# Attention output turned by four transposes, divided per query and turned back; expert tiles written out with the expert number loaded early

## The chip, the cores and the metric

The kernel runs on one core of a Trainium2 chip. The core has a matrix engine (TensorE, PE in the rows; PEld is its weight load), VectorE (DVE), ScalarE (ACT), GpSimd (POOL) and an engine that issues most DMAs (SyncE, SP). The metric is the device time of one execution in microseconds (us), the median of several runs.

## What is computed

A gated cross-attention and a mixture of eight experts, for 32 batches of 100 queries of 128 channels. Each batch has 1444 context rows; 16 heads of 8 channels; each token goes to its best two experts.

```
x = x + tanh(g_xattn) * xattn(layernorm(x), ctx, Wq, Wkv, Wo)
      Q = x Wq^T; K, V = ctx Wkv^T
      O = softmax(Q K^T * SCALE) V        # per head; O: 100 queries x 128
      return O Wo^T
x = x + tanh(g_ffn) * ffn(layernorm(x), wqkv, w1, w2)
      logits per expert from a small attention; the two best, softmax of them
      per token and chosen expert: (silu(x w1_a^T) * (x w1_g^T)) w2^T * score, summed
```

## The kernel before

All engines run programs of their own and meet at semaphores. The attention is a loop over 32 batches `i`, each of 12 steps `m`, all written out in straight line. In a step PE makes two units `u` of transposed scores in bf16 (`scores`, L1383), ACT takes their exponentials (`exps`, L779, one instruction of 800 columns each), and PE multiplies those of the step before with V (`product`, L1397). V carries columns of ones, so the sums of the exponentials, the denominators, come out of the same product.

Between them stands work for other batches. A table `PLAN` gives it by batch, step and place: `a` is after the first unit of scores, `b` after the second, `c` after the products. A piece of it, a use, takes one bank of PSUM (two for `k` and `v`) from a ring of three banks, 4 to 6, in the order of the program. PE, before it writes a bank, waits in `freed` until the use that held it was read out. The uses: `s` is a piece of the raw scores of the next batch (`make_scores`, L1286), of which DVE takes the maximum (L926), 39 to a batch; `k` and `v` project context rows (L1264, L1275); `m` turns the maxima; `o` and `y` finish the attention of the batch before; `n`, `r`, `c` route its tokens. Each engine goes through the same table, in its own order: ACT does both exponentials of a step first, and then its part of the uses of that step.

The end of one batch's attention, in step 1 to 3 of the next batch:

- ACT copies the product from PSUM to `o_sum` (`copy_o`, L740, step 0). In it head pairs and halves are spread over 128 partitions and four groups of 100 query columns; numerators and denominators stand on different partitions.
- `o`, step 1, place b: `gather` (L1299) multiplies `o_sum` with two tables of ones and zeros, `pden` and `pnum`, four matmuls of 100 columns each in float32. Each runs as two passes, so there are 16 in the rows. The bank then holds each channel's denominator and numerator, channels on the partitions.
- DVE, `divide`: a reciprocal of 128x100 (L951) and a product of 128x100 (L955) to `o_norm`, which frees the bank.
- `y`, step 3, place b: `make_y` (L1305) multiplies with Wo, and DVE adds the result to `xs` (L961) and takes statistics (L906).

After the last batch the same uses stand in `TAIL`, among the routing of the last tokens. Tokens are then sorted by expert in DRAM, and 57 tiles of 128 rows go through their experts, in a pipeline over tiles `s`. SP loads a tile (L538), PE turns it (`turn_x`, L1434), ACT copies it (L830), PE makes the hidden layer (L1448, two matmuls of 352 columns, four passes), ACT takes silu (L846), DVE the product (L1220), PE turns that in three pieces (L1466), ACT copies (L851, L853), PE makes the output of the tile before last (L1457, three matmuls, six passes), DVE scales it (L1225), POOL scatters it to DRAM (L581). In PE's order a step is: turn_x(s+1), hidden(s), output(s-2), turn hidden(s-1).

`tiles` (L435 on) runs this: tiles 0 to 3 written out, then a loop of 13 rounds of four tiles, whose tile numbers, semaphore counts and addresses are computed in registers, then the last tile. `expert` (L1427) reads the number of a tile's expert from `table` into a register, just ahead of hidden(s); the registers are not kept from round to round, so the first two tiles of a round read that of tile s-2 again.

Of the kernel before, what the change touches and what calls it, by code (L numbers as in the profile page):

```python
# [34 lines left out]
ALU = mybir.AluOpType  # L35
# [37 lines left out]
PEEL = 4  # L73
SLOTS = 4
assert (TILES - 1 - PEEL) % SLOTS == 0
# [23 lines left out]
def schedule():  # L99
# [62 lines left out]
TAIL = [("o", B - 1, 0), ("c", A_LAST, 0), ("y", B - 1, 0), ("n", LAST, 0), ("r", LAST, 0), ("c", LAST, 0)]  # L162
# [45 lines left out]
def build(nc, x, ctx_t, g_x, g_f, wq_t, wk_t, wv_t, wo_t, wr_t, w1_t, w2_t,  # L208
          ident, head_mask, pick_num, pick_den, rank, pack, out):
    with ExitStack() as stack:  # L210
# [26 lines left out]
        den_inv = sb("den_inv", [128, NQ])  # L237
# [9 lines left out]
        pnum = sb("pnum", [128, 4, 128])  # L247
        pden = sb("pden", [128, 4, 128])
# [107 lines left out]
        inv_ready = sem("inv_ready")  # L356
        on_ready = sem("on_ready")
# [42 lines left out]
        def freed(eng, kind, b, n):  # L400
# [9 lines left out]
            elif kind == "o":  # L410
                eng.wait_ge(on_ready, b + 1)
# [21 lines left out]
        def tiles(eng, body, lag=0):  # L433

            values = {}
            for s in range(PEEL):
                body(s, s // SLOTS, s % SLOTS, s, values)
            with eng.Fori(0, (TILES - 1 - PEEL) // SLOTS) as it:  # L440
                values = {}
                for s in range(PEEL, PEEL + SLOTS):
                    body(it * SLOTS + s, it + s // SLOTS, s % SLOTS, s, values)
            values = {}
            for s in range(TILES - 1, TILES + lag):
                body(s, s // SLOTS, s % SLOTS, s, values)
# [3 lines left out]
        def _(sp):  # L450
# [14 lines left out]
            for dst, src in ((hmask[:], head_mask), (wv[0:L, :], wv_t), (wv[L:2 * L, :], wv_t), (wo[:], wo_t),  # L465
                             (wr[:], wr_t), (rnk[:], rank), (pnum[:], pick_num), (pden[:], pick_den),
                             (packed[:], pack)):
                sp.dma_start(dst, src).then_inc(const_in, DMA)
# [3 lines left out]

            def held(value):

                return value if isinstance(value, int) else sp.snap(sp.to_reg(value))
# [54 lines left out]
            def load_tile(s, turn, slot, step, values):  # L530
                row = sp.value_load(table[0:1, 0, bass.ds(s, 1)], min_val=0,
                                    max_val=E * REGION + (SPARE - 1) * 128)
                if not isinstance(s, int) or s >= SLOTS:
                    past = s - (SLOTS - 1)
                    past = past if isinstance(past, int) else sp.snap(sp.to_reg(past))
                    sp.wait_ge(t_x_turned, past)
                    sp.wait_ge(t_dest_ready, past)
                sp.dma_start(t_row[:, slot, :], rows_d[bass.ds(row, 128), :]).then_inc(t_row_in[slot], DMA)  # L538

            tiles(sp, load_tile)  # L540
# [16 lines left out]
        def _(pool):  # L557
# [55 lines left out]
            pool.wait_ge(const_in, DMA * 11)  # L613
# [33 lines left out]
            put = pool.alloc_register("put")  # L647
            pool.reg_mov(put, PEEL + 1)

            def put_tile(s, turn, slot, step, values):  # L650
                if isinstance(s, int):
                    pool.wait_ge(t_y_ready, s + 1)
                else:
                    pool.wait_ge(t_y_ready, put)
                    pool.reg_add(put, put, 1)
                scatter(y_d, t_dest[:, slot:slot + 1], t_y[:, slot, :], t_y_out[slot])

            tiles(pool, put_tile)


        @block.scalar
        def _(act):
# [68 lines left out]
            act.wait_ge(const_in, DMA * 11)  # L731
# [4 lines left out]
            def copy_o(b):  # L736
# [3 lines left out]
                act.activation(o_sum[:], ps[:, OB, 0:4 * NQ], ACT.Copy).then_inc(o_copied, 1)  # L740

# [41 lines left out]
            for i in range(B):  # L783
                for m in range(KT):
# [7 lines left out]
                    for pos in "abc":  # L792
                        for kind, b, n in PLAN.get((i, m, pos), ()):
# [3 lines left out]
                            elif kind == "v":  # L797
                                take_v(b, n)
                            elif kind == "n":
# [14 lines left out]
            for kind, b, n in TAIL:  # L814
                if kind == "n":
# [721 lines left out]
```

## Time and profile before

| | us |
|---|---|
| median of 3 runs | 1462.69 (1460.97 to 1465.61) |
| the profiled execution | 1461.5 |
| its span, first to last instruction | 1459.0 |
| PE busy | 1299.4 (89%) |
| DVE busy | 1028.3 (70%) |
| ACT busy | 855.8 (59%) |
| POOL busy | 573.7 (39%) |

The span covers the start (normalised x, Q and the first raw scores), the attention from about 95 to 1229 us, routing and sorting to about 1274 us, the expert tiles to about 1430 us, and adding up to the end. 2.5 us of the profiled execution lie outside its span. Matmuls overlap: the time between the starts of two of them is what the first one holds PE; the duration of one also has its run through the array.

### The profile page before, as it was taken

The page shows a single profiled execution, that of the slowest core. Times are in us where ns is not written, and L with a number is a line of the kernel's source. Part 1 is how long each engine was busy: PE and PEld are TensorE (multiplying, and loading weights), DVE is VectorE, ACT ScalarE, POOL GpSimd, SP SyncE. Part 2 cuts the span into 40 slices and gives each one's busy share as a digit, 9 for nine tenths or more (in the row PEclk, how much of TensorE's full clock was granted, in tenths as well). Part 3 has the DMA queues.
Part 4 walks back from the last instruction along what each step waited for, and adds up shares of the span by engine and source line. Part 5 has one row for each costly group of instructions (what it writes and reads, how often), then busy time and mean ns, then how long its engine had stood idle before and what let it go on. Part 6 is the DMA issues. An engine that isn't in the chain of part 4 may idle for free.

```text
span 1459.0 us, 34795 instructions
## 1 busy us (share of the span) xinstructions
PE 1299.4 (89%) x13120; PEld 792.2 (54%) x13121; DVE 1028.3 (70%) x2250; ACT 855.8 (59%) x1421; POOL 573.7 (39%) x576
## 2 busy tenths in 40 slices
PE   2789999999999999999999999999999997099991
PEld 1235656555655565556556555655566565067771
DVE  6967777787778787877787878777877764333333
ACT  2246667566767675667666666665767565044440
POOL 6044443333544254335343543254326303523331
PEclk9769999999999999999999999999999999599996
DMA  5446665656666666665666666666666554111115
GB/s 118 49 63 86 81 77 77 77 77 77 88 77 77 77 89 77 77 77 89 77 77 77 89 77 77 77 88 77 77 77 89 76 67 148 45 46 49 51 47 144
DMA packets 94802, 114.63 MB, mean 79 GB/s; under 512 B 38420, under 2 KB 63636, under 8 KB 94530
## 3 DMA queue, kind: packets, MB, share of 16 engines
q1 hardware_dynamic: 89250, 104.49, 51.4%
q0 software_dynamic: 5408, 8.15, 2.4%
q8 instruction: 99, 1.62, 0.6%
q14 instruction: 45, 0.37, 0.1%
HBM read 26.09 MB, written 10.30 MB: 25 GB/s over the span
## 4 chain that ended last, share of the span: by engine, by line
PE 74%; DVE 14%; issue 5%; DMA 2%; POOL 2%; ACT 2%; SPq 1%; DVEq 0%; ACTq 0%; POOLq 0%
PE ps L1397 18%; PE ps L1286 17%; PE ps L1383 17%; DVE maxes L926 6%; PE ps L1448 5%; PE ps L1275 4%; PE ps L1299 4%; PE ps L1264 4%; DVE choice L1019 2%; POOL sorted_rows L581 2%; PE ps L1457 1%; DVE v_ones L1220 1%; DVE xn L893 1%; SPq L545 1%; ACT v_ones L846 1%
## 5 line engine op out<-in xcount | busy, mean ns | idle before, releaser
L926 DVE TENSOR_REDUCE maxes<-ps 128x1 f32<-128x482 f32 (+3 forms) x1248 | 748.7, 648 | 170.6 <-PE ps L1286 166.3
L779 ACT ACTIVATE probs<-ps 128x800 f32<-128x800 f32 (+1 forms) x768 | 613.9, 839 | 261.2 <-PE ps L1383 255.8
L1286 PE MATMUL ps<-k_hi,q_block 128*128 128x482 bf16 (+3 forms) x1248 | 412.2, 384 | 28.3 <-DVE maxes L926 25.8
L1383 PE MATMUL ps<-q_stack,k_stack 98*128 98x200 bf16 (+1 forms) x3072 | 363.3, 252 | 1.7 <-ACT probs L779 1.5
L1397 PE MATMUL ps<-probs,v_ones 128*32 128x200 f32 x6144 | 348.1, 343 | 4.5 <-issue 4.5
L1383 PEld LDWEIGHTS ps<-q_stack,k_stack 98*128 98x128 bf16 (+1 forms) x3072 | 271.7, 102 | 97.3 <-issue 44.2
L605 POOL TENSOR_TENSOR k_mid<-k_full,k_hi 128x361 bf16<-128x361 f32 x128 | 113.1, 883 | 509.6 <-ACT k_hi L705 498.3
L1397 PEld LDWEIGHTS ps<-probs,v_ones 128*32 128x32 f32 x6144 | 161.7, 109 | 160.1 <-issue 73.2
L1286 PEld LDWEIGHTS ps<-k_hi,q_block 128*128 128x128 bf16 (+1 forms) x1248 | 111.0, 100 | 178.3 <-DVE maxes L926 102.0
L610 POOL TENSOR_TENSOR k_lo<-k_rest,k_mid 128x361 bf16<-128x361 f32 x128 | 112.5, 879 | 10.1
L607 POOL TENSOR_TENSOR k_rest<-k_full,k_hi 128x361 f32<-128x361 f32 x128 | 112.2, 876 | 0.0
L594 POOL TENSOR_TENSOR q_block<-q_part,hmask 128x1600 bf16<-128x1600 bf16 x32 | 92.0, 2875 | 37.9 <-PE ps L1286 37.8
L696 ACT ACTIVATE k_full<-ps 128x722 f32<-128x722 f32 (+1 forms) x84 | 50.7, 628 | 79.5 <-PE ps L1264 55.3
L581 POOL DMA_INDIRECT expert_out<-v_ones,t_dest x57 | 55.2, 968 | 106.1 <-DVE v_ones L1225 102.5
L581 POOL DMA_INDIRECT sorted_rows<-choice,place x64 | 64.0, 1000 | 75.0 <-DVE place L1130 48.5
L718 ACT ACTIVATE v_ones<-ps 128x256 f32<-128x256 f32 (+1 forms) x128 | 50.0, 434 | 71.7 <-PE ps L1275 71.7
L1448 PE MATMUL ps<-k_stack,v_ones 128*128 x228 | 83.3, 489 | 7.8 <-DVE v_ones L1220 5.1
L1220 DVE TENSOR_TENSOR v_ones<-v_ones,ps 128x352 f32<-128x352 f32 x57 | 29.7, 521 | 62.8 <-ACT v_ones L846 62.8
L1264 PE MATMUL ps<-ctx,wk 64*128 64x361 f32 x256 | 58.9, 531 | 16.2 <-DMA ctx<-in_ctx_t 7.5
L1275 PE MATMUL ps<-wv,ctx 64*128 64x128 f32 (+1 forms) x768 | 61.7, 293 | 3.5 <-DVE maxes L926 1.8
L1275 PEld LDWEIGHTS ps<-wv,ctx 64*128 64x128 f32 (+1 forms) x768 | 48.1, 184 | 24.5 <-DVE maxes L926 18.8
L846 ACT ACTIVATE v_ones<-ps 128x352 f32<-128x352 f32 x57 | 26.4, 463 | 53.4 <-PE ps L1448 53.4
(143 smaller groups left out, 966.6 us busy)
## 6 DMA issues: line engine op xcount, KB each, us to landing
k_stack<-k_hi SPq DMA_DIRECT2D x96, 361.0 KB, 8.7
k_stack<-k_mid SPq DMA_DIRECT2D x64, 361.0 KB, 14.9
ctx<-in_ctx_t SPq DMA_DIRECT2D x64, 180.5 KB, 3.3
k_stack<-k_lo SPq DMA_DIRECT2D x32, 361.0 KB, 17.2
q_stack<-q_part SPq DMA_DIRECT2D x384, 12.5 KB
v_ones<-sorted_rows SPq DMA_DIRECT2D x57, 65.0 KB, 1.8
k_stack<-expert_out SPq DMA_DIRECT2D x16, 200.0 KB
k_stack<-in_w_t SPq DMA_DIRECT2D x1, 2816.0 KB, 9.5
```

The lines of the kernel that those rows point to most:

```text
L581: pool.indirect_dma_start(dst, bass.IndirectOffsetOnAxis(ap=where, axis=0), src, None) \
L605: pool.tensor_tensor(k_mid[:, par, of], k_full[:, of], k_hi[:, par, of], ALU.subtract) \
L607: pool.tensor_tensor(k_rest[:, of], k_full[:, of], k_hi[:, par, of], ALU.subtract) \
L610: pool.tensor_tensor(k_lo[:, par, of], k_rest[:, of], k_mid[:, par, of], ALU.subtract) \
L779: act.activation(probs[0:r, u % 4, :].rearrange("p (a n) -> p a n", a=2), ps[0:r, 2 * (u % 2):2 * (u % 2) + 2, 0:CT], ACT.Exp).then_inc(ex ...
L926: dve.tensor_reduce(maxes[0:r, b % 2, t, c:c + 1], ps[0:r, BANKS["s", b, n][0], 0:CH[c]], AX.X, ALU.max).then_inc(sm_taken, 1)
L1264: mm = pe.matmul(ps[:, banks[h], 0:QUARTER], wk[half, :], ctx[half, b % 2, c * QUARTER:(c + 1) * QUARTER], start=True, stop=True)
L1275: mm = pe.matmul(ps[0:r, banks[h], at_:at_ + D], ctx[rows, b % 2, t * 128:t * 128 + r], wv[rows, :], start=True, stop=True)
L1286: pe.matmul(ps[0:r, BANKS["s", b, n][0], 0:CH[c]], rows, k_hi[:, b % 2, CO[c]:CO[c] + CH[c]], start=True, stop=True).then_inc(sm_made, 1)
L1383: mm = pe.matmul(ps[0:r, 2 * (u % 2) + n // 2, (n % 2) * PW:(n % 2 + 1) * PW], k_stack[0:KROWS, i % 2, hp, at_:at_ + r], q_stack[0:KROWS, ...
L1397: mm = pe.matmul(ps[32 * n:32 * n + 32, OB, half * PW:(half + 1) * PW], v_ones[:, i % 2, t, 4 * half + n, :], probs[:, u % 4, n * PW:(n + ...
L1448: mm = pe.matmul(ps[:, 2 * par + n, 0:F], t_x[:, par, :], w1[:, bass.ds(e * (2 * F) + n * F, F)], start=True, stop=True)
```

## The change

Two parts.

1. The end of a batch's attention is done with queries on the partitions. `turn_sums` turns `o_sum` in four transposes of 128x100 to 100x128, in one bank. `divide` then takes reciprocals of 16 denominators per query and multiplies each head's 8 channels with them, in two instructions of 64 columns, to `o_head` in SBUF. A new use `z`, step 2, place a, ahead of that step's `s`, turns `o_head` back by one transpose (`turn_heads`) into a bank of the ring; ACT copies it to `o_norm` (`take_heads`), in the order of its uses, so after both exponentials of step 2. `y` is as before. The tables `pnum` and `pden` and their two loads go.
2. `tiles` is written out for all 57 tiles, with constants in place of registers in every engine's waits and addresses. PE reads the expert's number of tile s+1 right after hidden(s), ahead of output(s-2), and keeps it until output(s+1).

```diff
         if i >= 1:
             put(i, 1, "b", ("o", i - 1, 0))
+            put(i, 2, "a", ("z", i - 1, 0))
             put(i, 3, "b", ("y", i - 1, 0))
...
-TAIL = [("o", B - 1, 0), ("c", A_LAST, 0), ("y", B - 1, 0), ...
+TAIL = [("o", B - 1, 0), ("c", A_LAST, 0), ("z", B - 1, 0), ("y", B - 1, 0), ...
...
             elif kind == "o":
+                eng.wait_ge(oh_ready, b + 1)
+            elif kind == "z":
                 eng.wait_ge(on_ready, b + 1)
...
-        def tiles(eng, body, lag=0):
...
-            with eng.Fori(0, (TILES - 1 - PEEL) // SLOTS) as it:
...
+        def tiles(body, lag=0):
+            for s in range(TILES + lag):
+                body(s, s // SLOTS, s % SLOTS)
...
+            def take_heads(b):
+                act.wait_ge(oh_turned, b + 1)
+                if b >= 1:
+                    act.wait_ge(y_made, b)
+                act.activation(o_norm[:], ps[:, BANKS["z", b, 0][0], 0:NQ], ACT.Copy).then_inc(on_ready, 1)
...
             def divide(b):
-                bank = BANKS["o", b, 0][0]
+                bank = ps[0:NQ, BANKS["o", b, 0][0], :].rearrange("q (a u n c) -> q a u n c", a=2, u=2, n=4)
+                to = o_head[:].rearrange("q (a n u d) -> q a u n d", a=2, n=4, u=2)
+                inv = den_inv[:].rearrange("q (a u) n -> q a u n", a=2)
                 dve.wait_ge(nd_made, b + 1)
-                dve.reciprocal(den_inv[:], ps[:, bank, 0:NQ]).then_inc(inv_ready, 1)
+                dve.reciprocal(inv, bank[:, :, :, :, 2 * HD]).then_inc(inv_ready, 1)
                 dve.wait_ge(inv_ready, b + 1)
                 if b >= 1:
-                    dve.wait_ge(y_made, b)
-                dve.tensor_tensor(o_norm[:], ps[:, bank, 128:128 + NQ], den_inv[:], ALU.mult).then_inc(on_ready, 1)
+                    dve.wait_ge(oh_turned, b)
+                for u in (0, 1):
+                    last = dve.tensor_tensor(to[:, :, u], bank[:, :, u, :, u * HD:(u + 1) * HD],
+                                             inv[:, :, u].unsqueeze(3).to_broadcast([NQ, 2, 4, HD]), ALU.mult)
+                last.then_inc(oh_ready, 1)
...
-            def gather(b):
-                bank = BANKS["o", b, 0][0]
+            def turn_sums(b):
                 pe.wait_ge(o_copied, b + 1)
-                for pick_, at_ in ((pden, 0), (pnum, 128)):
-                    for n in range(4):
-                        mm = pe.matmul(ps[:, bank, at_:at_ + NQ], pick_[:, n, :], o_sum[:, n * NQ:(n + 1) * NQ],
-                                       start=(n == 0), stop=(n == 3))
+                for n in range(4):
+                    mm = pe.transpose(ps[0:NQ, BANKS["o", b, 0][0], n * 128:(n + 1) * 128],
+                                      o_sum[:, n * NQ:(n + 1) * NQ], idn[:])
                 mm.then_inc(nd_made, 1)
+            def turn_heads(b):
+                pe.wait_ge(oh_ready, b + 1)
+                pe.transpose(ps[:, BANKS["z", b, 0][0], 0:NQ], o_head[:], idn[0:NQ, 0:NQ]).then_inc(oh_turned, 1)
...
-                if not isinstance(s, int) or s < TILES:
-                    e = expert(values, s, step)
+                if s < TILES:
+                    e = experts[s]
                     pe.wait_ge(t_x_ready, s + 1)
...
                     mm.then_inc(t_h_made, 1)
-                if not isinstance(s, int) or s >= 2:
-                    e = expert(values, s - 2, step - 2)
+                    if s + 1 < TILES:
+                        load_expert(s + 1)
+                if s >= 2:
+                    e = experts.pop(s - 2)
```

## Rows read from the trace of the kernel before

**Rows 1.** The page: busy time by engine; the chain that ended last, by engine.

```profile
PE 1299.4 (89%) x13120; PEld 792.2 (54%) x13121; DVE 1028.3 (70%) x2250; ACT 855.8 (59%) x1421; POOL 573.7 (39%) x576
...
PE 74%; DVE 14%; issue 5%; DMA 2%; POOL 2%; ACT 2%; SPq 1%; DVEq 0%; ACTq 0%; POOLq 0%
```

**Rows 2.** Chain of waits, 668 to 677 us (start, us, what, how many).

```profile
670.05 1.79 PE ps L1299 x16
...
674.52 0.82 PE ps L1397 x16
675.34 0.86 PE ps L1264 x4
```

**Rows 3.** Timeline, same stretch: start, us, engine, line, tiles, count [idle before].

```profile
671.68 0.37 PE L1286 MATMUL ps<-k_hi,q_block 128*128 128x482 bf16 x1
671.88 0.78 DVE L951 RECIPROCAL den_inv<-ps 128x100 f32<-128x100 f32 x1 [1.09 <-PE ps L1299]
...
673.01 0.51 PE L1383 MATMUL ps<-q_stack,k_stack 98*128 98x200 bf16 x4
...
673.55 1.57 ACT L779 ACTIVATE probs<-ps 128x800 f32<-128x800 f32 x2 [2.62 <-PE ps L1383]
...
674.14 0.10 PEld L1286 LDWEIGHTS ps<-k_hi,q_block 128*128 128x128 bf16 x1 [0.23 <-DVE maxes L926]
```

**Rows 4.** Groups by line and shape: count, busy us, mean ns, idle before.

```profile
L1466 PE MATMUL ps<-idn,v_ones 128*128 128x128 f32 x114 | 22.1, 274 | 0.0
...
L955 DVE TENSOR_TENSOR o_norm<-ps,den_inv 128x100 f32<-128x100 f32 x32 | 8.4, 262 | 1.1
...
L1076 DVE RECIPROCAL route<-route 100x32 f32<-100x32 f32 x7 | 2.4, 342 | 0.0
...
L1102 DVE RECIPROCAL pick<-pick 100x4 f32<-100x4 f32 x7 | 1.2, 167 | 0.0
...
L747 ACT ACTIVATE x_turned<-ps 128x100 f32<-128x100 f32 x1 | 0.3, 253 | 14.5 <-PE ps L1311 14.5
```

**Rows 5.** Timeline of PE in the expert tiles that are written out.

```profile
1281.71 1.35 PE L1448 MATMUL ps<-k_stack,v_ones 128*128 x4
...
1283.57 0.49 PE L1466 MATMUL ps<-idn,v_ones 128*128 128x128 f32 x3
...
1284.01 1.35 PE L1448 MATMUL ps<-k_stack,v_ones 128*128 x4
1285.19 0.83 PE L1457 MATMUL ps<-k_stack,v_ones 128*128 x6
1285.86 0.49 PE L1466 MATMUL ps<-idn,v_ones 128*128 128x128 f32 x3
1286.19 0.27 PE L1434 MATMUL ps<-idn,v_ones 128*128 128x128 f32 x1
```

**Rows 6.** Stretch of the 13 rounds: us, busy us (instructions) by engine, granted clock, DMA.

```profile
1286.51:1423.04 136.53, 129.22 (x728) 97.21 (x728) 52.12 (x209) 60.93 (x208) 50.32 (x52) 1.00 0.17 49
```

**Rows 7.** Waits in that stretch: us in total, times, longest.

```profile
DVE t_gate L1210 <- DMA expert_out<-v_ones,t_dest: 31.0, 52, 2.1
...
PEld ps L1448 <- issue: 16.6, 40, 0.6
PEld ps L1457 <- issue: 6.5, 26, 0.3
```

**Rows 8.** PE's reads of the expert number: count, ns (min/median/max), first and last start.

```profile
L1427 PEldq FUSED_REGOPS  x163: 46/151/165, 1275.6 to 1424.9; - x163
L1427 PEldq TENSOR_LOAD <-table x85: 297/301/489, 1275.1 to 1424.5; - x85
```

**Rows 9.** Chain of waits in the attention: an idle stretch of PE without a releaser.

```profile
611.59 1.89 issue
```

**Rows 10.** Timeline after the last batch.

```profile
1233.76 0.78 DVE L951 RECIPROCAL den_inv<-ps 128x100 f32<-128x100 f32 x1
...
1234.99 0.20 ACT L762 ACTIVATE spots<-ps 128x32 f32<-128x32 f32 x1 [0.90 <-PE ps L1330]
...
1236.81 0.34 DVE L961 SCALAR_TENSOR_TENSOR xs<-ps,g_tanh,xs 100x128 f32<-100x128 f32 x1
```

**Rows 11.** Timeline of the start: a table's load, and DVE's first instruction behind the tables.

```profile
14.90 0.43 SPq L468 DMA_DIRECT2D pden<-in_pick_den  x1
...
56.18 0.17 DVE L1151 COPY run<-packed 128x8 f32<-128x8 f32 x1
```

More of the change, by code:

```diff
@@ L72 @@
 SPARE = E
-PEEL = 4
 SLOTS = 4
-assert (TILES - 1 - PEEL) % SLOTS == 0
 ROW = D + 2
@@ L528, in _, with load_tile @@
             sp.wait_ge(table_ready, 2)
-            def load_tile(s, turn, slot, step, values):
-                row = sp.value_load(table[0:1, 0, bass.ds(s, 1)], min_val=0,
+            def load_tile(s, turn, slot):
+                row = sp.value_load(table[0:1, 0, s:s + 1], min_val=0,
                                     max_val=E * REGION + (SPARE - 1) * 128)
[L533 to L537, printed above, removed]
+                if s >= SLOTS:
+                    sp.wait_ge(t_x_turned, s - SLOTS + 1)
+                    sp.wait_ge(t_dest_ready, s - SLOTS + 1)
                 sp.dma_start(t_row[:, slot, :], rows_d[bass.ds(row, 128), :]).then_inc(t_row_in[slot], DMA)
-            tiles(sp, load_tile)
+            tiles(load_tile)
             for slot in range(SLOTS):
@@ L645, in _, with put_tile @@
             put_rows(LAST)
[L647 to L655, printed above, removed]
+            def put_tile(s, turn, slot):
+                pool.wait_ge(t_y_ready, s + 1)
                 scatter(y_d, t_dest[:, slot:slot + 1], t_y[:, slot, :], t_y_out[slot])
-            tiles(pool, put_tile)
+            tiles(put_tile)
         @block.scalar
@@ L854, in act_tile @@
                         .then_inc(t_turn_ready, 1)
-            tiles(act, act_tile, lag=1)
+            tiles(act_tile, lag=1)
         @block.vector
@@ L1207, in take_dest @@
                 dve.wait_ge(t_row_in[slot], (turn + 1) * DMA)
-                if not isinstance(s, int) or s >= SLOTS:
+                if s >= SLOTS:
                     dve.wait_ge(t_y_out[slot], turn * DMA)
@@ L1211, in take_dest, with dve_tile @@
                 dve.tensor_copy(t_dest[:, slot:slot + 1], t_row[:, slot, D + 1:D + 2]).then_inc(t_dest_ready, 1)
-            def dve_tile(s, turn, slot, step, values):
+            def dve_tile(s, turn, slot):
                 par = slot % 2
-                if not isinstance(s, int) or s < TILES:
+                if s < TILES:
                     take_dest(s, turn, slot)
                     dve.wait_ge(t_silu_done, s + 1)
-                    if not isinstance(s, int) or s >= 2:
+                    if s >= 2:
                         dve.wait_ge(t_turned, s - 1)
@@ L1221, in dve_tile @@
                         .then_inc(t_hid_ready, 1)
-                if not isinstance(s, int) or s >= 2:
+                if s >= 2:
                     last = (slot + 2) % SLOTS
@@ L1226, in dve_tile @@
                                       ALU.mult).then_inc(t_y_ready, 1)
-            tiles(dve, dve_tile, lag=2)
+            tiles(dve_tile, lag=2)
             for c in range(NCH):
@@ L1346, in make @@
                 elif kind == "o":
-                    gather(b)
+                    turn_sums(b)
+                elif kind == "z":
+                    turn_heads(b)
                 elif kind == "y":
@@ L1422, in _, with load_expert, pe_tile @@
             pe.wait_ge(table_ready, 2)
-            def expert(values, s, key):
-                if key not in values:
-                    values[key] = pe.value_load(table[0:1, 1, bass.ds(s, 1)], min_val=0, max_val=E - 1)
-                return values[key]
+            experts = {}
+            def load_expert(s):
+                experts[s] = pe.value_load(table[0:1, 1, s:s + 1], min_val=0, max_val=E - 1)
+            load_expert(0)
             def turn_x(s, turn, slot):
                 pe.wait_ge(t_row_in[slot], (turn + 1) * DMA)
-                if not isinstance(s, int) or s >= 1:
+                if s >= 1:
                     pe.wait_ge(t_x_ready, s)
                 pe.transpose(ps[:, 6, 0:128], t_row[:, slot, 0:D], idn[:]).then_inc(t_x_turned, 1)
-            def pe_tile(s, turn, slot, step, values):
+            def pe_tile(s, turn, slot):
                 par = slot % 2
-                if isinstance(s, int) and s == 0:
+                if s == 0:
                     turn_x(0, 0, 0)
-                if not isinstance(s, int) or s + 1 < TILES:
+                if s + 1 < TILES:
                     turn_x(s + 1, turn + (slot + 1) // SLOTS, (slot + 1) % SLOTS)
-                if not isinstance(s, int) or s < TILES:
-                    e = expert(values, s, step)
+                if s < TILES:
+                    e = experts[s]
                     pe.wait_ge(t_x_ready, s + 1)
-                    if not isinstance(s, int) or s >= 2:
+                    if s >= 2:
                         pe.wait_ge(t_hid_ready, s - 1)
@@ L1468, in pe_tile @@
                     mm.then_inc(t_turned, 1)
-            tiles(pe, pe_tile, lag=2)
+            tiles(pe_tile, lag=2)
 _OUT = (B, NQ, D)
```

62 lines of the change are left out of this document (26 added, 36 removed).

## The prediction, made before the run

> **What bounds the kernel now.** I read the busy times first, then the chain that ended last, then the two stretches that the change touches. PE is busy 89% of the span and carries 74% of the chain [rows 1], so time is saved where PE issues less, or waits less, and lost where it waits anew. In the attention the chain runs through PE's own matmuls one behind the other [rows 2]; DVE and ACT wait for PE there (ACT 2.62 us ahead of the exponentials of step 2, DVE 1.09 us ahead of its reciprocal [rows 3]). So work taken from DVE or ACT brings nothing there by itself, and a matmul taken from PE counts in full until PE has to wait for something.
>
> In the rounds of the expert tiles, 728 matmul instructions at 14 a tile are 52 tiles in 136.53 us, 2.63 us a tile [rows 6]. The tile that is written out ahead of them takes 1284.01 - 1281.71 = 2.30 us from one hidden layer to the next, and is packed: hidden layer 1285.19 - 1284.01 = 1.18, output 1285.86 - 1285.19 = 0.67, three turns 0.33, turn_x 0.11 up to the next hidden layer (1284.01 - 1283.57 = 0.44 for these four) [rows 5]. So a round's tile has 0.33 us more than PE's work. The waits name it: PE's weight loads ahead of the hidden layer and of the output end on "issue" 66 times, 16.6 + 6.5 us, that is, on nothing but PE's own instruction stream [rows 7]. In that stream stand register sums and the reads of the expert number, 85 reads of 0.30 us for 57 tiles [rows 8].
>
> **Part 2, the expert tiles (cost first, as it is the surer).** Written out, the four tiles at the front already run at 2.30 with their read right ahead of the hidden layer. I take 2.30 for the 52 tiles: 52 x 2.30 = 119.6, so 136.5 - 119.6 = **-16.9 us**. It can't go below, as PE is packed at 2.30. Upwards there is the read's new place, ahead of the output: 57 reads of 0.30 and a register sum of 0.15 [rows 8], 0.45 us. It is covered if it is over before the output may start, and that waits for PE to finish the hidden layer, 1.18 us [rows 5]. What is queued behind the read on PE are the output, the turns and the next hidden layer. Bare, it would cost 0.45 a tile against the 0.33 gained, 52 x 0.12 = 6 us more than now. I take zero: 0.45 is well below 1.18. What is late next: DVE waits for the scatter of four tiles before, 31.0 us in 52 waits now [rows 7], 0.6 us a tile. Those waits stand ahead of its product and are hidden, since the product then waits for silu anyway; a period shorter by 0.33 shortens two periods of slack by 0.66, and they may begin to show. PE meets them two tiles later only. I allow 0 to 4 us for that: part 2 is -13 to -17, and -9 if half of it stays.
>
> **Part 1, the matmuls.** `gather` holds PE for 1.79 us in each batch [rows 2], 16 passes of 0.112. Four transposes of the expert tiles (128 rows, 128 columns, float32) take 0.44 from the first one's start to the start of what follows [rows 5]; those of `o_sum` have 100 columns to load and 128 to stream, so I take 0.44 too. That is -1.35 at the scores of step 2. `turn_heads` adds 0.11 ahead of that step's first `s`. Bounds: 0.11 each is the least any row shows; the most is their whole duration, 0.274 [rows 4], as if nothing overlapped. The four in a row start 0.11 apart [rows 5], so I take that.
> The Trainium skill (TensorE: Matmul & The Clock Gate, Part 4: PE-mode transpose) tells of about 275 ns for a transpose inside a kernel. The duration in the trace agrees, the distance of starts doesn't; by 275 ns each the five would come to 1.38 us, an estimate, and only 0.4 us would be won.
>
> **Part 1, the new wait.** I walked the ring through the table with `z` in it. `z` of step 2, then s (place a), s, s (place b): three banks, so the third `s` of step 2 needs `z`'s bank, and PE waits there until ACT has copied it. ACT does that after both exponentials of the step. Before the change [rows 3]: scores of step 2 at 673.01, exponentials 673.55 to 675.12, third `s` at 674.15 (its weight load at 674.14). After, on the same clock: scores at 673.01 - 1.35 = 671.66, exponentials to 675.12 - 1.35 = 673.77. The second exponential still finds its scores done, since `z` delays them by 0.11 and ACT needs some 0.75 for the first. The copy of 128x100 takes 0.25 [rows 4]; ACT's instructions overlap by about 0.11 (two exponentials of 0.84 in 1.57), so it ends at 673.91, and with 0.05 to the wait's end the third `s` starts at 673.96. That is 674.15 - 673.96 = 0.19 us earlier, not 1.35: 1.16 us of the gain turn into a wait. Queued behind it on PE: the products of step 2, `k` and the scores of step 3 (the products at 674.52, `k` at 675.34 [rows 2]); they all move by the same 0.19, and ACT's and DVE's later work with them. In batches where DVE's routing steps now delay `k` a little, that delay falls inside the wait; I take 0.25 as the mean. Thirty batches have scores for another batch in step 2: 30 x 0.25 = -7.5. In the last one there is no `s` behind `z`; the 1.35 less ACT's 0.25 are kept, -1.1. Bounds per batch: with a copy of no length 0.44 gained; with transposes of 0.274 the scores come only 1.79 - 4 x 0.274 = 0.69 earlier, and the third `s` 0.47 later than now.
>
> **Part 1, the rest.** DVE's reciprocal of 128x100 and product, 0.78 + 0.26 [rows 3, 4], become a reciprocal of 16 columns (between 0.17 for 4 and 0.34 for 32 columns [rows 4]: 0.25) and two products of 64 columns of at most 0.26 each. DVE is free for it at 671.88 - 1.09 = 670.79 [rows 3], so it is done by about 671.6, and PE reaches `z` behind its scores at about 672.0. Each 0.1 us beyond that would be a wait of PE at `z`. In the attention it is worth nothing, as PE sets the pace. After the last batch DVE itself is on the path: reciprocal at 1233.76, then product, -0.4. `z`'s turn and copy there must be done before DVE adds `y` at 1236.81; ACT is free from 1235.19 on, and 0.25 + the matmul of `y` (0.43 or less) fit in [rows 10]. The two loads, issued until 15.3 us, are hidden: PE and DVE begin on what waits for the tables at 56 us, behind DVE's own chain [rows 11]. Nothing is gained; without that cover it would be SP's 0.8 us of issue.
>
> **Sum.** -16.9 - 7.5 - 1.1 - 0.4 = -25.9. From the profiled execution's 1461.5 that is 1435.6, rounded to 1436; the median of the runs is 1.2 us above that execution, within their spread.
>
> **The rivals.**
> A (forecast): 1436; with attention -2 to -17 and tiles -13 to -17, 1427 to 1447. Chance 0.72.
> B, the wait at the third `s` costs nothing, because something I did not see held PE there before. Then 1.35 - 0.11 = 1.24 for 31 batches, -38, with the tiles: 1461.5 - 38.4 - 0.4 - 16.9 = 1406. For it: ACT idles 2.62 us there [rows 3]. Against it: that idle time is used up by the earlier scores, and ACT's order puts the copy last. 0.06.
> C, the turns of `o_sum` don't overlap (0.274 each): the third `s` is 0.47 late in 30 batches, +14, and the tiles still give -17: 1458. For it: the first of them waits for ACT's copy of `o_sum`; against it: rows 5. 0.08.
> D, the change doesn't shorten the tiles: the read ahead of the output is bare, or the scatter's landing becomes the bound. 1461.5 - 9 = 1452 with a period as now, 1458 with the read bare. 0.10.
> E, slower: the written-out tiles must be fetched, and PE stops for it. The place is PE's stream in the 52 tiles; the price of a stop 1.89 us, as once in the attention [rows 9]. With one in three tiles, 17 x 1.89 = 32 against the gain of 26: 1468. It decides from 14 stops on. Against it: the attention is written out as well, PE has most of its 13120 matmuls there [rows 1], and "issue" is 5% of the chain. 0.04.
> The Trainium skill (Advanced Engine Details and Errata, ISA Cache) has instructions cached in lines of 256. That speaks for fetches in code without a loop, here some nine for PE, an estimate from 40 instructions a tile; with every one bare at the row's 1.89 it would take back 17 us.
>
> **How the numbers follow.** A measurement tells about 0.3%, 4.4 us, from no change. Faster by more than that are A, B, D without the bare read (0.08) and a quarter of C (turns that overlap in part): 0.88. Within it are the rest of C and D, 0.08. Slower: E, 0.04. The range leaves out B and E and the far end of C: 1424 to 1454.
>
> **What the profile after would show.** Right: hidden layers 2.30 us apart in all tiles, 57 reads of the table, no "issue" ahead of them; in step 1 four transposes in 0.44; in step 2 the third `s` waiting about 1 us for ACT's copy in 30 batches, and step 1 and 2 together 0.2 to 0.3 shorter. Wrong: no such wait at the third `s` (B), turns further apart than 0.11 (C), a period over 2.4 with waits for DVE or the scatter (D), or idle stretches of 1 to 2 us without a releaser in the tiles (E).

## The result, and the profile after

| | before | after |
|---|---|---|
| time, median (range of 4 runs) | 1464.15 us (1460.97 to 1467.06) | 1443.26 us (1439.85 to 1448.66) |
| ratio | | 0.9861, 95% interval 0.9819 to 0.9904 |
| profiled execution, its span | 1461.5 us, 1459.0 us | 1448.66 us, 1446.9 us |
| first scores of batch 0 | 95.86 us | 98.95 us |
| attention, from there to its last scores | 1130.93 us | 1132.72 us |
| from there to the first hidden layer | 49.24 us | 48.98 us |
| first to last hidden layer | 146.96 us | 130.71 us |
| last hidden layer to the end | 36.0 us | 35.5 us |

The change is 20.9 us faster, 1.4%; 25.9 had been forecast. The interval of the ratio stands for 14 to 26.5 us, so the total alone can't say which terms of the forecast held; the stretches have to. The lower five rows are starts read in PE's timeline, each stretch against the same one of before. Their differences are +3.1, +1.8, -0.3, -16.2 and -0.5, in sum -12.1 us, the difference of the two spans; the profiled execution of after is the slowest of its four. So the tiles gave what they should, and start and attention are where the rest stayed.

The page of after: busy time; the group of the `s` matmuls with the idle time ahead of them (compare [rows 1]).

```profile
PE 1262.7 (87%) x12768; PEld 756.9 (52%) x12768; DVE 1021.4 (71%) x2282; ACT 861.4 (60%) x1460; POOL 573.7 (40%) x576
...
L1277 PE MATMUL ps<-k_hi,q_block 128*128 128x482 bf16 (+3 forms) x1248 | 420.3, 388 | 60.1 <-ACT o_norm L724 28.8
```

PE is busy 36.7 us less, and the span of these two executions fell by 12.1, a third of that. The last row names one receiver of the rest: 28.8 us in which PE waits for ACT's copy of `z`, a wait that the kernel before didn't have.

**Tiles.** PE's timeline of a written-out tile, from its hidden layer to the next; the stretch of nearly all of them (us, busy by engine, clock, DMA); the waits in it; PE's reads of the expert number (compare [rows 5 to 8]).

```profile
1286.16 1.35 PE L1444 MATMUL ps<-k_stack,v_ones 128*128 x4
1287.34 0.83 PE L1455 MATMUL ps<-k_stack,v_ones 128*128 x6
...
1288.45 1.35 PE L1444 MATMUL ps<-k_stack,v_ones 128*128 x4
...
1285.25:1411.36 126.11, 125.68 (x761) 100.92 (x760) 57.73 (x216) 63.85 (x217) 51.32 (x53) 1.00 0.20 56
...
DVE t_gate L1201 <- DMA expert_out<-v_ones,t_dest: 34.4, 42, 2.2
...
PEld ps L1455 <- issue: 3.6, 7, 0.8
...
PE ps L1455 <- DVE v_ones L1216: 0.4, 2, 0.2
...
L1422 PEldq TENSOR_LOAD <-table x57: 297/303/482, 1267.9 to 1408.6; - x57
```

Hidden layers start 1288.45 - 1286.16 = 2.29 us apart, and PE is busy 125.68 of 126.11 us. "Issue" ahead of the hidden layers is gone and 57 reads are left. DVE's wait for the scatter shows again (34.4 us), and PE's own waits for DVE are 0.4 us in all. Seven weight loads of the output still end on "issue", and four of these tiles take 2.5 to 2.8 us: 1.5 us in all.

**Attention.** The batch of [rows 2, 3], in the timeline of after (PE and ACT).

```profile
672.50 0.51 PE L1378 MATMUL ps<-q_stack,k_stack 98*128 98x200 bf16 x4
...
673.60 0.60 PE L1288 MATMUL ps<-idn,o_sum 128*100 128x128 f32 x4
674.04 0.37 PE L1277 MATMUL ps<-k_hi,q_block 128*128 128x482 bf16 x1
...
675.37 0.51 PE L1378 MATMUL ps<-q_stack,k_stack 98*128 98x200 bf16 x4
675.71 0.25 PE L1294 MATMUL ps<-idn,o_head 100*128 100x100 f32 x1
...
677.36 0.26 ACT L724 ACTIVATE o_norm<-ps 128x100 f32<-128x100 f32 x1
...
677.68 0.38 PE L1277 MATMUL ps<-k_hi,q_block 128*128 128x482 bf16 x1 [0.96 <-ACT o_norm L724]
```

Four turns take 674.04 - 673.60 = 0.44 us; from the scores of step 1 to those of step 2 it is 675.37 - 672.50 = 2.87 us, against 4.22 before: the forecast -1.35. Then the third `s` of step 2 stands for 0.96 us until ACT's copy is done. Read in this way for all 30 batches, step 2 takes 4.25 us in all but the last, where it took 3.17 in the mean, and steps 1 and 2 together take 0.22 to 0.30 less in 23 batches.

In the other seven they take *more*, 0.36 to 0.38 in six and 0.61 in the last. These are the batches that stand two after a group, a set of batches whose tokens are routed together; DVE routes them there. One of them, PE and DVE, after:

```profile
308.46 0.42 DVE L1060 TENSOR_TENSOR outer<-outer,mixed 100x256 f32<-100x256 f32 x1
308.73 0.60 PE L1288 MATMUL ps<-idn,o_sum 128*100 128x128 f32 x4
308.91 0.42 DVE L1064 TENSOR_REDUCE route<-outer 100x32 f32<-100x256 f32 x1
309.25 1.21 DVE L911 TENSOR_REDUCE maxes<-ps 128x1 f32<-128x482 f32 x2
...
309.95 0.38 PE L1277 MATMUL ps<-k_hi,q_block 128*128 128x482 bf16 x1 [0.62 <-DVE maxes L911]
```

and the same place before:

```profile
308.08 0.42 DVE L1073 TENSOR_REDUCE route<-outer 100x32 f32<-100x256 f32 x1
308.42 1.22 DVE L926 TENSOR_REDUCE maxes<-ps 128x1 f32<-128x482 f32 x2
308.74 1.06 PE L1299 MATMUL ps<-o_sum,pnum 128*128 128x100 f32 x8
...
309.63 0.37 PE L1286 MATMUL ps<-k_hi,q_block 128*128 128x482 bf16 x1
```

DVE has two routing instructions of 0.42 us ahead of the maxima there. The sixteen matmuls used to hide that; behind four turns PE waits 0.62 us for DVE, and then, one step later, for ACT's copy as well.

The attention's +1.8 us is made up so: steps 1 and 2 of 30 batches -3.1 (23 with -5.9 together, seven with +2.8), the last batch -1.4, steps 5 to 7 +6.4, the rest -0.1. Steps 5 to 7 were not touched. Their sum over 30 batches was 304.1 us before and 310.5 after, and in the runs below that leave this part of the plan as it is, 300.6 to 311.1, whichever kernel: their scatter, with stops of PE of up to 2.5 us without a releaser, makes no gain or loss of the change. What these stops are, the trace of the DMA queues suggests. In the two kernels eight stops of PE in the attention end on "issue" and last over 0.6 us, and each ends 2.8 to 3.7 us after the start of a packet of 16 KB on a queue of kind "instruction" (q8), of which there is one in some 12 us. No run moved such a packet, so this is an association and not a shown cause. Steps 1 and 2, on the other hand, repeat to 0.1 us in their sum over 30 batches (221.6 us before and in the tiles-only kernel; 218.5 after and in five runs with the same plan), so small terms are read there and not in the total.

**Start.** DVE's serial chain of the norm and POOL's first instructions, after:

```profile
19.05 0.86 POOL L590 TENSOR_TENSOR k_mid<-k_full,k_hi 128x361 bf16<-128x361 f32 x1 [9.72 <-DMA g_in<-in_g_f]
19.08 0.87 DVE L864 TENSOR_SCALAR tmp<-tmp 100x32 f32<-100x32 f32 x1
19.88 0.86 POOL L592 TENSOR_TENSOR k_rest<-k_full,k_hi 128x361 f32<-128x361 f32 x1
20.25 0.35 DVE L867 RECIPROCAL tmp<-tmp 100x32 f32<-100x32 f32 x1 [0.29 <-ACT tmp L643]
...
20.82 0.87 POOL L595 TENSOR_TENSOR k_lo<-k_rest,k_mid 128x361 bf16<-128x361 f32 x1
20.86 0.87 DVE L869 TENSOR_TENSOR tmp<-tmp 100x32 f32<-100x32 f32 x1
21.76 0.79 DVE L870 TENSOR_SCALAR tmp<-tmp 100x32 f32<-100x32 f32 x1
22.59 0.80 DVE L871 TENSOR_TENSOR rstd<-tmp 100x32 f32<-100x32 f32 x1
```

and before:

```profile
20.44 0.19 DVE L886 TENSOR_TENSOR rstd<-tmp 100x32 f32<-100x32 f32 x1
20.67 0.86 POOL L605 TENSOR_TENSOR k_mid<-k_full,k_hi 128x361 bf16<-128x361 f32 x1 [11.36 <-DMA g_in<-in_g_f]
```

Without the two tables' loads POOL, which waits for the constants, begins to part `k` at 19.05 instead of 20.67, 1.6 us earlier. Before, that was just behind DVE's chain; now it is in the midst of it, and four short DVE instructions take 0.8 to 0.9 us instead of 0.2. `rstd` is done at 23.4 instead of 20.6, and the first scores come 3.1 us later.

### The profile page after: what moved, and what is told of

Its sections match the earlier page's. It is cut to its first block, busy times and chain, and to the rows that moved or that the text cites. A ratio compares the mean times of both kernels' runs of the same rounds, so it can differ in the third digit from the quotient of the medians.

```text
span 1446.9 us, 33598 instructions
## 1 busy us (share of the span) xinstructions
PE 1262.7 (87%) x12768; PEld 756.9 (52%) x12768; DVE 1021.4 (71%) x2282; ACT 861.4 (60%) x1460; POOL 573.7 (40%) x576
## 4 chain that ended last, share of the span: by engine, by line
PE 74%; DVE 12%; issue 6%; ACT 3%; DMA 2%; POOL 2%; SPq 1%; ACTq 0%; POOLq 0%
PE ps L1392 19%; PE ps L1277 18%; PE ps L1378 17%; DVE maxes L911 6%; PE ps L1444 5%; PE ps L1266 4%; PE ps L1255 4%; PE ps L1455 3%; ACT probs L763 2%; DVE choice L1010 2%; POOL sorted_rows L566 1%; PE ps L1464 1%; SPq L530 1%; PE ps L1288 1%; DMA xs<-in_x 1%
## 5 line engine op out<-in xcount | busy, mean ns | idle before, releaser
L1277 PE MATMUL ps<-k_hi,q_block 128*128 128x482 bf16 (+3 forms) x1248 | 420.3, 388 | 60.1 <-ACT o_norm L724 28.8
L595 POOL TENSOR_TENSOR k_lo<-k_rest,k_mid 128x361 bf16<-128x361 f32 x128 | 112.7, 880 | 10.0
L674 ACT ACTIVATE k_full<-ps 128x361 f32<-128x361 f32 (+1 forms) x88 | 50.9, 607 | 104.5 <-PE ps L1255 80.7
L1444 PE MATMUL ps<-k_stack,v_ones 128*128 x228 | 79.3, 472 | 0.0
L1455 PEld LDWEIGHTS ps<-k_stack,v_ones 128*128 128x128 f32 x342 | 46.4, 191 | 15.7 <-issue 5.5
```

Source lines behind the costliest of these rows:

```text
L595: pool.tensor_tensor(k_lo[:, par, of], k_rest[:, of], k_mid[:, par, of], ALU.subtract) \
L1277: pe.matmul(ps[0:r, BANKS["s", b, n][0], 0:CH[c]], rows, k_hi[:, b % 2, CO[c]:CO[c] + CH[c]], start=True, stop=True).then_inc(sm_made, 1)
L1444: mm = pe.matmul(ps[:, 2 * par + n, 0:F], t_x[:, par, :], w1[:, bass.ds(e * (2 * F) + n * F, F)], start=True, stop=True)
```

## The experiments

The theory after these readings: the tiles' gain is PE's own stream and stands alone; of the attention's 1.35 us a batch the wait at the third `s` takes 1.1, because `z` holds the bank until ACT's copy, and in seven batches DVE's routing takes more; the start is lost to POOL beside DVE. The rivals: another cause for each of the four. Step times below are distances of scores in PE's timeline, as above, the median or mean over batches 1 to 30.

**1 and 2. Each part alone.** The first keeps the attention and its tables and writes the tiles out; the second does the reverse (`z`, four turns, no tables, tiles in their loop).

> The kernel before with part 2 alone: the expert tiles written out, the expert number read behind the hidden layer; the attention and its tables as before. Theory (the tiles' gain is PE's own stream, as forecast): hidden layers 2.30 us apart in the 52 tiles instead of 2.63, some -16 us, so the time before less 16, about 1448, and the first scores of batch 0 at about 96 us, as before. Rival (the gain in the tiles came in part through the changed attention, another clock or other placement of the code): a period between 2.35 and 2.63, a gain of 0 to 10.

> The kernel before with part 1 alone: the four transposes, the division per query, z, and the tables pick_num and pick_den gone; the tiles stay in their loop. Theory: steps 1 and 2 together 0.25 us shorter in most batches, but longer by some 0.4 in the seven batches two after a group, and the first scores of batch 0 some 3 us later than before; together -5 to +3, so within 0.3% of the time before. Rival (the forecast as it stood): -9, with nothing lost at the start.

Tiles alone: 1447.85 us, ratio 0.9868 (0.9844 to 0.9893), hidden layers 2.29 us apart, first scores at 96.42. Turns alone: 1462.31, ratio 0.9971 (0.9947 to 0.9995), first scores at 97.85. Against 1465.86 of before on that chip that is -18.0 and -3.6, in sum -21.6 where the whole change has -20.9: the parts add. The waits of the second kernel: at the third `s` in the attention; ahead of the hidden layers in the loop's tiles.

```profile
PE ps L1305 <- ACT o_norm L749: 28.8, 30, 1.0
...
PEld ps L1471 <- issue: 16.1, 38, 0.6
```

Both theories hold: the "issue" of [rows 7] is still there where the loop is, and 28.8 us of new wait come with `z`.

**3. `z` behind the two `s`.**

```diff
         if i >= 1:
             put(i, 1, "b", ("o", i - 1, 0))
-            put(i, 2, "a", ("z", i - 1, 0))
             put(i, 3, "b", ("y", i - 1, 0))
...
+        if i >= 1:
+            put(i, 2, "b", ("z", i - 1, 0))
```

> The changed kernel with one entry of the plan moved: z stands at place b of step 2, behind both scores for the other batch, instead of at place a ahead of them. Theory (the third s of step 2 waits only because z holds the bank that it needs until ACT has copied it): the thirty waits of about 1 us at ACT's copy go, and the time falls by some 29 us against the changed kernel, to about 1414. Rival (what stands there is the exponentials' or the maxima's own time, and the copy is only the last by a little): the wait is put down to DVE's maxima or ACT's exponentials instead, and the time falls by less than 8 us.

1428.84 us, ratio to before 0.974 (0.9716 to 0.9765); the changed kernel had 0.9861, so the move is worth some 18 us by the two ratios. The wait for ACT's copy is gone, as the theory has it, and step 2 falls from 4.25 to 3.54 us: 0.71 x 30 = 21 us. It doesn't fall to the 3.28 or so that `z`'s 0.11 alone would leave. The rest is seen in the timeline, at `z`'s weight load:

```profile
662.93 0.14 PEld L1295 LDWEIGHTS ps<-idn,o_head 100*128 100x128 f32 x1 [0.47 <-DVE maxes L912]
```

Now `z` needs the bank of the step's first `s`, and DVE's maxima of it are late; of what the copy's wait had cost, some 0.24 us a batch go to DVE. So neither side had it whole: the cause is the copy, the price of 29 us is too high.

**4 and 8. The start: the loads back, or POOL held.** The first takes the two (unused) loads in again; the second adds one line.

```diff
             pool.wait_ge(cleared, 8)
+            pool.wait_ge(xn_ready, 1)
             part_k(0, 0)
```

> The changed kernel with the two tables pick_num and pick_den loaded again, though nothing uses them, and the engines waiting for 11 loads as before. Theory (without these loads POOL begins to part k of batch 0 some 1.6 us earlier, beside DVE's serial chain of the norm, and stretches it): DVE's short instructions there are back at about 0.2 us from 0.8, the first scores of batch 0 are at about 96 us instead of 99, and the time is about 3 us less than that of the changed kernel. Rival (the later start is chance, or comes of the removed reciprocals' other placement): the first scores stay at about 99 us.

> The changed kernel with one wait added on POOL: it begins to part k of batch 0 only when DVE has written the first normalized row xn, as it did by chance before. Theory (POOL's instructions of 0.87 us beside DVE's serial chain stretch the short ones from 0.2 to 0.8): the chain of the norm is short again, the first scores of batch 0 are at 96 us instead of 99. Rival (the loads' transfers, not POOL, delay DVE): the short instructions stay at 0.8 and the first scores at 99.

The end of DVE's chain, POOL's first instruction and the first scores, with the loads kept:

```profile
20.41 0.19 DVE L874 TENSOR_TENSOR rstd<-tmp 100x32 f32<-100x32 f32 x1
...
21.10 0.86 POOL L593 TENSOR_TENSOR k_mid<-k_full,k_hi 128x361 bf16<-128x361 f32 x1 [11.77 <-DMA g_in<-in_g_f]
...
95.59 0.51 PE L1381 MATMUL ps<-q_stack,k_stack 98*128 98x200 bf16 x4
```

and with POOL held:

```profile
20.57 0.19 DVE L872 TENSOR_TENSOR rstd<-tmp 100x32 f32<-100x32 f32 x1
...
22.16 0.89 POOL L590 TENSOR_TENSOR k_mid<-k_full,k_hi 128x361 bf16<-128x361 f32 x1 [12.82 <-DVE xn L879]
...
96.07 0.69 PE L1379 MATMUL ps<-q_stack,k_stack 98*128 98x200 bf16 x4
```

Shown from both sides: DVE's chain is short again and the first scores are back at 96 us, also where the loads stay away. In the six other kernels without loads that leave POOL alone the first scores were at 97.2 to 99.2 us, so the loss is 1 to 3 us, and 3.1 was its upper end. The whole time moved little more than the runs scatter (1441.71 with the loads; one run of 1438.78 with POOL held), so these rest on the timeline.

**5. The expert number read late.**

```diff
-            load_expert(0)
...
+                    load_expert(s)
...
-                    if s + 1 < TILES:
-                        load_expert(s + 1)
```

> The changed kernel with each expert number read right ahead of its own hidden layer, no longer a tile earlier behind the hidden layer. Theory (what went with the loop are the register sums and the loop's own work; the read has cover at either place): hidden layers still 2.29 us apart, the time of the changed kernel within 4 us. Rival (the early read is what brought the tiles' gain): the read of 0.30 us and its sum of 0.15 lie bare in each tile, hidden layers 2.6 to 2.75 us apart, 52 tiles x 0.3 to 0.45 = 16 to 23 us more than the changed kernel.

1441.09 us in one run. Hidden layers, and PE's "issue" waits in the tiles:

```profile
1303.09 1.35 PE L1443 MATMUL ps<-k_stack,v_ones 128*128 x4
1305.48 1.45 PE L1443 MATMUL ps<-k_stack,v_ones 128*128 x4
...
PEld ps L1452 <- issue: 1.5, 5, 0.4
PEld ps L1443 <- issue: 1.3, 5, 0.3
```

Most tiles take 2.29 us, some 2.39 as these two; first to last hidden layer is 131.55 us against 130.71 with the early read. So writing the tiles out is what brings the gain, and the early read is worth 1 us or nothing.

**6. The copy made twice.**

```diff
             if b >= 1:
                 act.wait_ge(y_made, b)
+            act.activation(spare[:, b % 2, :], ps[:, BANKS["z", b, 0][0], 0:NQ], ACT.Copy)
             act.activation(o_norm[:], ps[:, BANKS["z", b, 0][0], 0:NQ], ACT.Copy).then_inc(on_ready, 1)
```

> The changed kernel, in which ACT copies z's bank twice, first into a spare tile and then into o_norm, so that the bank comes free one copy later. Theory (in the third s of step 2 PE waits for this copy and for nothing else): step 2 is longer by one copy less its overlap, 0.15 to 0.25 us, in each of the 30 batches, 5 to 7 us over the attention. Rival (exponentials or maxima end as late as the copy): step 2 keeps its 4.25 us.

ACT's two copies, the third `s` in the timeline, and the waits of the attention:

```profile
672.43 0.26 ACT L725 ACTIVATE spare<-ps 128x100 f32<-128x100 f32 x1
672.56 0.27 ACT L726 ACTIVATE o_norm<-ps 128x100 f32<-128x100 f32 x1
...
672.89 0.38 PE L1279 MATMUL ps<-k_hi,q_block 128*128 128x482 bf16 x1 [1.11 <-ACT o_norm L726]
...
PE ps L1279 <- ACT o_norm L726: 33.2, 30, 1.1
```

The copies start 0.13 us apart, PE's wait grows from 0.96 to 1.11, step 2 from 4.25 to 4.39 in the median batch: on the theory's side and at the lower edge of the 0.15 to 0.25 that it expected, since the overlap of ACT's instructions is half a copy. The sum of steps 1 and 2 over 30 batches grows by 4.3 us, where 5 to 7 were expected; the one run's total of 1441.33 doesn't show it.

**7. The routing steps spread otherwise.**

```diff
-                take, names = names[:2 if m % 2 == 0 else 1], names[2 if m % 2 == 0 else 1:]
+                n = (1, 1, 2, 2, 2, 2, 2, 1, 2, 1, 1)[m]
+                take, names = names[:n], names[n:]
```

> The changed kernel with DVE's first routing steps two batches after a group spread otherwise: one instead of two at step 0, two each from step 2 to 6. Theory (in the seven batches where step 1 shrank by 0.55 instead of 1.35, PE waits for DVE's maxima, which the two routing steps of 0.42 us at step 0 delay; the 1.79 us of matmuls that are gone had covered that): step 1 shrinks there by 0.9 to 1.35 instead of 0.55, step 2 grows by up to 0.2 more, some 3 us over seven batches. Rival (DVE is late there for another reason): step 1 of these batches keeps its 3.65 us or so.

The place of the second timeline of the attention above:

```profile
307.44 0.38 PE L1278 MATMUL ps<-k_hi,q_block 128*128 128x482 bf16 x1 [0.19 <-DVE maxes L912]
```

One routing instruction less at step 0, and PE's wait falls from 0.62 to 0.19 us; step 1 of the seven batches from 3.67 to 3.22, step 2 unchanged. Over 30 batches steps 1 and 2 lose 3.2 us, as expected. The routing instructions are the cause. They are delayed and not hidden, though: this spread has two of them in step 5, PE then waits for DVE's maxima in steps 6 and 7 (0.37 and 0.19 us in batch 6), and in the three of the seven batches whose later steps are otherwise undisturbed step 6 grows from 2.63 to 3.08 and step 7 from 3.22 to 3.47, while step 9 falls from 2.86 to 2.45. Of the 0.45 us gained at step 1 such a batch keeps 0.18.

**9. `z` still later.** At place c of step 2, ahead of `k`.

```diff
-            put(i, 2, "a", ("z", i - 1, 0))
...
+        if i >= 1:
+            put(i, 2, "c", ("z", i - 1, 0))
         if i + 2 < B:
             put(i, 2, "c", ("k", i + 2, 0))
```

> The changed kernel with z still later than at place b: at place c of step 2, behind the products of the first unit and ahead of k. With z at place b step 2 took 3.54 us, 0.35 more than before the change: 0.11 for z itself and about 0.24 in which PE waits at z for DVE's maxima of the step's first s. Theory (that wait needs only cover): step 2 takes 3.3 us, 0.2 less than with z at place b, and k, the products and step 3 keep their times. Rival (z's copy or k's banks come late in turn, since ACT has less time ahead of y): step 3 grows by what step 2 loses.

1424.09 us in one run, but step 2 is 3.54 us as at place b and step 3 has not grown: neither theory. The waits of `k` (L1256) in the attention show what is late next:

```profile
PE ps L1256 <- DVE maxes L912: 5.7, 25, 0.3
```

`k` needs the banks of two `s`, and waits for DVE's maxima of the last where `z` had waited for those of the first. With ACT's copy out of the way DVE ends step 2.

**10. POOL's part of `k` last.**

```diff
-            part_k(0, 0)
             pool.wait_ge(q_scaled, 1)
             block_q(0, 0)
             block_q(1, 1)
+            pool.wait_ge(q_split, NCH)
+            part_k(0, 0)
             part_k(1, 1)
             pool.wait_ge(q_scaled, NCH)
```

> The changed kernel with POOL parting k of batch 0 only after the norm's last chunk is split, the q blocks first. Even before the change DVE's twelve writes of xn had taken 10 us beside POOL, against 0.37 us for one alone, 4 in all. Theory (POOL stretches these as well): xn is done some 5 us earlier, and the first scores of batch 0 are at 90 to 93 us. Rival (POOL's parts then come too late, or DVE waits for the rows' loads): the first scores are at 96 us or later.

1432.66 us in one run, first scores at 91.09, 8 us earlier than in the profiled execution of the changed kernel. DVE's first twelve writes of `xn` take 3.25 us together; beside POOL they took 7.45 in the changed kernel and 10.55 before. Of DVE and POOL in that start:

```profile
26.52 6.08 POOL L579 TENSOR_TENSOR q_block<-q_part,hmask 128x1600 bf16<-128x1600 bf16 x2 [17.20 <-ACT q_part L664]
26.99 2.90 DVE L888 CAST q_part<-q_rest 128x400 bf16<-128x400 f32 x1
...
34.58 0.37 DVE L888 CAST q_part<-q_rest 128x400 bf16<-128x400 f32 x1
```

What is left of the same kind: a cast of 0.37 us takes 2.90 beside POOL's `q_block`.

**11 and 12. The three moves together, and one `s` moved.** The first has `z` at place b, the other spread of the routing steps and POOL's part of `k` last. The second adds:

```diff
-MAXES = [(1, 1, 1), (2, 1, 1), (1, 2, 0), (0, 2, 1), (0, 3, 0), (2, 1, 1),
-         (2, 1, 1), (0, 2, 1), (0, 3, 0), (0, 3, 1), (0, 2, 0), (0, 1, 2)]
+MAXES = [(1, 1, 1), (2, 1, 1), (1, 1, 0), (0, 2, 1), (0, 3, 0), (2, 1, 1),
+         (2, 1, 1), (0, 2, 1), (0, 3, 0), (0, 3, 1), (1, 2, 0), (0, 1, 2)]
```

> The changed kernel with three moves that the other kernels showed: z at place b of step 2 behind both s, the routing steps spread otherwise, POOL's part of k of batch 0 behind the norm's last chunk. Theory (the three gains lie at separate places and add): step 2 at 3.54 us (-0.71 in 30 batches, -21), step 1 of seven batches at 3.2 instead of 3.67 (-3), first scores at 91 instead of 99 (-8), -32 in all against the profiled execution of the changed kernel, 1448.7, so about 1417. Rival (PE's time is taken up again by DVE, which is late anyway): less than 20 of it remains, 1429 or more.

> The kernel of the three moves with one score for the other batch taken from step 2 to step 10, so that k in step 2 waits for the maxima of two s there and not of three. Theory (the 0.35 us that step 2 still has over before stand for z, 0.11, and for DVE's maxima, 0.24): step 2 falls by 0.21 for the moved matmul and by 0.24 for the wait to about 3.1, step 10 grows by 0.21, a net of -0.24 x 30 = -7 us. Rival (DVE's maxima are as late at step 3 or at step 10): the sum of a batch's steps stays.

Three moves: 1419.04 us, ratio 0.9686 (0.9665 to 0.9707), first scores at 90.34, step 2 at 3.54, step 1 of the seven batches at 3.22: all three gains stand at their places. The time is within 2 us of the expected 1417, but that was counted from the slowest execution of the changed kernel; against its median and by the ratios the moves bring 24 to 26 us of the 32, as the routing's part comes back in steps 6 and 7 (experiment 7) and steps 5 to 7 scatter. It is the fastest kernel of all that ran.

With one `s` moved: 1426.18 us, ratio 0.9754 (0.973 to 0.9777), slower than without. Step 2 falls to 2.97, more than expected, but step 7 grows from 3.45 to 3.82 and step 10 from 2.87 to 3.27 in the median batch. In the seven batches step 8 grows from 2.37 to 3.50 in the mean; there the turn of the maxima waits for DVE:

```profile
PE ps L1285 <- DVE maxes L914: 8.2, 6, 1.4
```

The measurement is on the rival's side: what step 2 gains, DVE's maxima take back at other steps.

## Why the prediction came out as it did

**The tiles: right in size and reason.** -16.9 was forecast, and first to last hidden layer is 16.2 us shorter; alone the part gives -18.0. That the read is covered behind the hidden layer holds (no wait for it), but its new place was not needed for the gain (experiment 5). What might be late next, the scatter, had 0 to 4 us allowed; PE's waits for DVE in the tiles are 0.4.

**The gain at `gather` and its loss at the third `s`: right.** Four turns in 0.44, -1.35 at step 2's scores, and a new wait of 0.96 us in 30 batches, put down to the copy named. In 23 batches 0.22 to 0.30 us a batch remain, where 0.19 was worked out and 0.25 taken. Experiments 3 and 6 show that it is the bank and the copy; rivals B and C fall by the same rows. Last batch and tail, -1.1 and -0.4, came to -1.4 and -0.3 to the first hidden layer.

**The step that failed: "In batches where DVE's routing steps now delay `k` a little, that delay falls inside the wait; I take 0.25 as the mean."** The delay isn't at `k`, but at the third `s` of step 1, one step ahead of the wait. It therefore pushes the scores of step 2, and with them ACT's exponentials and copy, so the wait behind it stays nearly as long and the two add. The term 30 x -0.25 = -7.5 measured -3.1: seven batches lose 2.8 us where the forecast had them gain 1.75 (experiment 7, with one routing instruction moved, gives 3.2 of that back at step 1). The text had asked what hides the edit's own work, but not what the removed 1.35 us of matmuls had been hiding for another engine.

**The other that failed: the two loads, "Nothing is gained; without that cover it would be SP's 0.8 us of issue".** Its look was at SP and at who waits for the tables, and a loss was not considered. That the end of the loads was also POOL's start, and that POOL beside DVE's chain is dear, cost 3.1 us in the profiled execution and 1 to 3 in others (experiments 4 and 8).

**The sum.** With -3.1 for -7.5, and 1 to 3 us for the start, the forecast of -25.9 becomes -18.5 to -20.5; the medians differ by 20.9. The time lies within A's own 1427 to 1447, 7 us above its 1436: 5 us are missing from the gain, which these two terms explain, and the rest is the base, as the median of before is 1464.15 and not the 1461.5 from which the forecast counted. Part 1 was right in its direction and not in its size: -9.0 was forecast for it, and alone it gives -3.6. The range held because the tiles, two thirds of the sum, were right, and because A allowed the attention as little as -2.

Rival E's stops are there in small: four tiles are 0.2 to 0.5 us too long, 1.5 us, where one in three had been feared with 1.9 each. Between the first and the last hidden layer of the changed kernel the trace has eight of the 16 KB packets of q8, two in the kernel before and one where the turns stand alone, both with their loop; the prediction's estimate for PE was some nine fetches. The four long tiles start 2.1 to 2.6 us after such a packet. So the record speaks for fetches, mostly hidden; no run changed them alone.

## What to carry to other kernels

Ask of every instruction that is taken away, not only whether its time is on the path, but which waits of other engines it covered: here sixteen matmuls had hidden two routing steps, and two loads had kept POOL out of DVE's way. Where a new use enters a ring of buffers, walk the ring for the first later use that needs its buffer, and put it where that use comes late: one entry of the plan, moved, was worth 21 us of step time where the whole matmul saving had left 3. Work that is moved out of one wait can make another: of what the spread of the routing gained at step 1, later steps took more than half. Small terms are read from distances that repeat in the trace, as totals of this kernel scatter by several us.

## What the runs showed of the hardware

DVE's short instructions beside POOL's were the surprise. In the start of after, L869 starts 0.04 us after POOL's L595 and ends 0.04 us after it: 0.87 us for what takes 0.19 alone. The reciprocal L867 (0.35 us) is not stretched although POOL's instruction of 19.88 to 20.74 lies over it. A cast took 2.90 us beside `q_block`, 0.37 alone. The Trainium skill (SBUF — State Buffer, Who interferes with whom) has DVE and POOL share one pair of ports as a lock, for copies, casts and tensor-scalar forms in their two-port modes, and for DVE instructions with two SBUF inputs beside a POOL instruction that reads SBUF; the one that comes second waits for the other's end. The trace agrees in which instructions are stretched and in when they end.

ACT's copies of 128x100 cost 0.26 us each by their rows, yet two in a row start 0.13 apart, and a second one moved PE's start by 0.14 to 0.15 us (experiment 6).

PE's stops without a releaser follow 16 KB packets of the instruction queue q8. In the traces of all fourteen kernels 77 stops of over 0.6 us lie between 95 and 1230 us, and every one ends 2.8 to 4.0 us after the start of such a packet. Most of the packets, some 90 in that stretch of each kernel, have no such stop behind them.
